# Edge sums kept node by node: 128-place selections loaded, 256-wide rows streamed, tables stored from the sums

**Profile.** The page is one execution under the profiler, slowest core; times in us unless marked ns, Lnnn a source line. Parts: engine busy times, 40 slices in busy tenths (PEclk is TensorE's granted clock), DMA queues, the critical chain, the costliest instruction groups (busy, mean ns, idle before and its releaser), DMA issues. The chain is left out here.

```text
span 6076.3 us, 61102 instructions
## 1 busy us (share of the span) xinstructions
PE 4582.2 (75%) x21274; PEld 4041.6 (67%) x21275; DVE 1730.0 (28%) x5295; ACT 1081.6 (18%) x3416; POOL 3390.7 (56%) x3535
## 2 busy tenths in 40 slices
PE   6787777777777777798987777777677777774999
PEld 5667666666666666675656666666566666673666
DVE  7863333333211111143452111111311111133434
ACT  6802222222222222212231000000200000001221
POOL 0027777776677777700006777777277777743222
PEclk9995555555655555578985555555755555565999
DMA  2143333333333333300003333333233333325231
GB/s 66 37 94 96 105 105 105 105 105 97 113 105 105 105 105 105 105 8 21 0 23 112 105 105 105 105 105 104 71 105 105 105 105 105 105 70 169 63 98 50
DMA packets 275292, 547.56 MB, mean 90 GB/s; under 512 B 86114, under 2 KB 161107, under 8 KB 275009
## 3 DMA queue, kind: packets, MB, share of 16 engines
q0 software_dynamic: 168496, 457.67, 26.1%
q1 hardware_dynamic: 100246, 79.87, 4.3%
q10 hardware_dynamic: 6268, 6.40, 0.3%
HBM read 485.00 MB, written 61.69 MB: 90 GB/s over the span
## 5 line engine op out<-in xcount | busy, mean ns | idle before, releaser
L505 POOL DMA_INDIRECT WORK<-tab,SRC x3328 | 3179.6, 955 | 1875.7 <-issue 1012.2
L692 PE MATMUL PSA<-XIN,WORK 128*128 128x64 f32 x11648 | 2668.3, 424 | 1024.9 <-DMA WORK<-tab,SRC 756.6
L692 PEld LDWEIGHTS PSA<-XIN,WORK 128*128 128x128 f32 x11648 | 2538.6, 331 | 1155.1 <-DMA WORK<-tab,SRC 831.7
L1316 DVE TENSOR_TENSOR ACC<-ACC,PSA 128x128 f32 x832 | 238.7, 287 | 2750.7 <-PE PSA L692 2750.7
L959 ACT ACTIVATE XIN<-XIN,NRM 128x64 f32<-128x64 f32 x1456 | 386.8, 336 | 776.5 <-DVE XIN L1299 709.3
L692 PE MATMUL PSA<-XT,WORK 128*128 128x64 f32 x1664 | 381.5, 424 | 127.8 <-DMA WORK<-tab,SRC 105.0
L692 PEld LDWEIGHTS PSA<-XT,WORK 128*128 128x128 f32 x1664 | 362.8, 331 | 146.2 <-DMA WORK<-tab,SRC 119.7
L1299 DVE TENSOR_TENSOR XIN<-IOTA,DST 128x256 f32<-128x256 int16 x728 | 300.8, 414 | 76.0 <-issue 49.9
L642 PE MATMUL PSA<-ACC 128*49 128x128 f32 x1664 | 203.2, 274 | 47.9 <-ACT ACC L926 47.9
L883 PE MATMUL PSA<-ACC,WORK 128*128 128x256 f32 (+1 forms) x1024 | 223.2, 380 | 6.1 <-ACT WORK L1097 6.1
L642 PEld LDWEIGHTS PSA<-ACC 128*49 128x49 f32 x1664 | 179.9, 124 | 71.4 <-issue 71.3
(11 more groups left out here) (246 smaller groups left out, 3069.0 us busy)
## 6 DMA issues: line engine op xcount, KB each, us to landing
WORK<-tab,SRC POOLq DMA_INDIRECT x3328, 2.7
tab<-WORK SPq DMA_DIRECT2D x196, 128.0 KB, 1.8
ACC<-in_L_ffn_w SPq DMA_DIRECT2D x16, 1024.0 KB
slots_x<-FILL SPq DMA_DIRECT2D x4, 2080.0 KB, 22.4
ACC<-slots_x SPq DMA_DIRECT2D x8, 910.0 KB
before_y<-X SPq DMA_DIRECT2D x1, 6272.0 KB, 24.0
X<-in_x ACTq DMA_DIRECT2D x1, 6144.0 KB
out_x<-X SPq DMA_DIRECT2D x1, 6144.0 KB
```

What stands on the lines that cost most here:

```text
L505: po.indirect_dma_start(out=ROWS[c % (RS_ * Q)][:, 0:width], out_offset=None, in_=tab[:, :], in_offset=bass.IndirectOffsetOnAxis(ap=SRC[:, ...
L692: last = pe.matmul(PS[KC * h + c][:, 0:W], rows[:, c * P:(c + 1) * P], chosen[:, j * W:(j + 1) * W], start=(j == 0), stop=(j == Q - 1))
L1316: return ve.tensor_tensor(both, both, two[:, :, 0:W], ALU.add)
```

**Starting point.**

| what | value |
|---|---|
| three runs, us | 6080.28 (median), 6074.54, 6082.21 |
| profiled execution: its own time, and the span of its profile | 6078.04 us, 6076.3 us |
| PE busy | 4582.2 us, 75% of the span |
| PE weight loads busy | 4041.6 us, 67% |
| GpSimd (POOL) busy | 3390.7 us, 56% |
| VectorE (DVE) busy | 1730.0 us, 28% |
| ScalarE (ACT) busy | 1081.6 us, 18% |

**Computes.**

```python
def _gcn_layer(x, W, b, src, dst, norm, n_nodes):          # first graph block, two rounds
    xt = x @ W
    msg = xt[src] * norm[:, None]
    agg = jax.ops.segment_sum(msg, dst, num_segments=n_nodes)
    return jax.nn.relu(agg + b)
...
norm = edge_weight * jax.lax.rsqrt(deg_out[src] * deg_in[dst] + EPS)
h6 = _gcn_layer(h5_all, W6, b6, src, dst, norm, N_NODES)
h7 = _gcn_layer(h6, W7, b7, src, dst, norm, N_NODES)
out = h7 @ Wp + bp
...
def gcn_conv(h, W, b):                                     # second graph block, two rounds
    m = (h @ W)[src] * norm[:, None]
    return jax.ops.segment_sum(m, dst, num_segments=n) + b
x1 = gcn_conv(x, W1, b1)
x1 = x1 / jnp.maximum(jnp.linalg.norm(x1, axis=-1, keepdims=True), 1e-12)
x2 = gcn_conv(x1, W2, b2)
...
x = x + gnn(layernorm(x)); x = x + ffn(layernorm(x))       # twice, with other weights
```

**Change tried.** Selections become 128 edges by 128 places (a place is the node's number modulo 128, and a group's window of 64 nodes may lie over two tiles), TensorE loads the selection and streams the gathered rows, 256 wide, and the sums stand in ACC with nodes on partitions. VectorE adds them in two halves of 64 partitions. Where a dense product follows, each tile of sums is transposed on TensorE and copied out of PSUM (by ScalarE, in the third round by VectorE). Tables three and four are staged in ACC itself, so the transposes of each node's own row fall away. Some per-tile VectorE work moves into the rounds (`between`), the norms of round two are put on by VectorE rather than ScalarE, the squares of the third round move from VectorE to ScalarE, the clearing of ACC moves from GpSimd to ScalarE at the start, and the one-hots of the source nodes are 64 and 98 wide rather than 128 and 49. The gathers are as they were.

```diff
+LOW = 64
+HIGH = NP // LOW
 NPW = NP + W
 HB = 8
 NBT = NC // HB
-FIRST = NBT // 4
-assert FIRST + NT < NBT
+FIRST = NBT - 2 * NT
+assert FIRST > 0
...
-        SEL = [XIN[:, k * Q * W:(k + 1) * Q * W] for k in range(7)] + [XT[:, 0:Q * W]]
-        SELX, SELD, DEGS = (XT[:, k * Q * W:(k + 1) * Q * W] for k in (1, 2, 3))
+        WB, WC = WBC[:, 0:KC * D], WBC[:, KC * D:2 * KC * D]
+        REL = WBC[:, 0:EC]
+        DOX = NRM[0:LOW, 0:HIGH * 4]
+
+        SEL = [v[:, k * Q * P:(k + 1) * Q * P] for v, n in ((XIN, 3), (XT, 2)) for k in range(n)]
+        SELX = XT[:, 2 * Q * P:3 * Q * P]
+        SELD, DEGS = XIN[:, 3 * Q * P:3 * Q * P + Q * W], XT[:, 3 * Q * P:3 * Q * P + Q * W]
+        NS = len(SEL)
+        assert NS > AHEAD
...
+        def sums(t):
+            return ACC[:, t * D:(t + 1) * D]
+
+        def turned(n):
+            return 2 if n == 1 else BK
+
+        def slot_f(t, n):
+            return PS[8 - turned(n) + t % turned(n)][:, 0:D]
+
+        def slot_p(t):
             return PS[t % BK][:, 0:D]
 
-        def own(j):
-            return PSA[:, (4 + KC * (j % 2)) * 512:(4 + KC * (j % 2 + 1)) * 512]
-
-        def slot_8(t):
-            return PS[t % 8][:, 0:D]
-
-        def node_tile(t, c):
-            return ACC[:, c * NPW + t * P:c * NPW + (t + 1) * P]
+        def slot_d(t):
+            return PS[3 + t % 3][:, 0:D]
...
-                        sp.dma_start(tab[t * P:(t + 1) * P, 0:D], stage(t)).then_inc(s_st[b], 16)
+                        sp.dma_start(tab[t * P:(t + 1) * P, 0:D], sums(t) if k >= TAB3 else stage(t)).then_inc(s_st[b], 16)
...
-            po.wait_ge(s_metad, 32)
-            po.wait_ge(s_dgt, 1)
-            po.wait_ge(s_var, 1)
-            po.memset(SUMS[:, :, :], 0.0).then_inc(s_accz, 1)
...
-            clear_behind(s_u2)
+            clear_behind(s_tt)
...
-            def product(chosen, q, h):
-                for j in range(Q):
-                    rows = ROWS[q * Q + j]
-                    for c in range(KC):
-                        last = pe.matmul(PS[KC * h + c][:, 0:W], rows[:, c * P:(c + 1) * P],
-                                         chosen[:, j * W:(j + 1) * W], start=(j == 0), stop=(j == Q - 1))
+            def product(chosen, tiles, h):
+                for j, rows in enumerate(tiles):
+                    last = pe.matmul(PS[h][:, 0:D], chosen[:, j * P:(j + 1) * P], rows[:, 0:D],
+                                     start=(j == 0), stop=(j == Q - 1))
                 return last
...
-                    product(SEL[g % RS_], g % RS_, g % 4).then_inc(s_p, 1)
+                    product(SEL[g % NS], ROWS[g % RS_ * Q:(g % RS_ + 1) * Q], g % 4).then_inc(s_p, 1)
...
-            def tile_products(tiles, w, slot, slots, used, taken):
-                for t in tiles:
-                    if t >= slots:
-                        pe.wait_ge(taken, t - slots + 1)
+            def turn_sums(t, n):
+                if t >= turned(n):
+                    pe.wait_ge(s_ft, NT * n + t - turned(n) + 1)
+                for c in range(KC):
+                    last = pe.transpose(slot_f(t, n)[:, c * P:(c + 1) * P], sums(t)[:, c * P:(c + 1) * P], IDN[:, :])
+                last.then_inc(s_tt, 1)
+
+            def tile_products(w, used, taken, n):
+                for t in range(BK - 1):
+                    turn_sums(t, n)
+                for t in range(NT):
+                    if t + BK - 1 < NT:
+                        turn_sums(t + BK - 1, n)
+                    pe.wait_ge(s_ft, NT * n + t + 1)
+                    if t >= BK:
+                        pe.wait_ge(taken, t - BK + 1)
                     for c in range(KC):
-                        last = pe.matmul(slot(t), node_tile(t, c), w[:, c * D:(c + 1) * D],
+                        last = pe.matmul(slot_p(t), FT[t % BK][:, c * P:(c + 1) * P], w[:, c * D:(c + 1) * D],
                                          start=(c == 0), stop=(c == KC - 1))
                     last.then_inc(used, 1)
...
-            def own_rows(tiles, k, n):
-                for t in tiles:
-                    pe.wait_ge(s_put, NT * k + t + 1)
-                    if t % 4 == 0 and t >= 8:
-                        pe.wait_ge(s_tc, ND * n + t // 4 - 1)
-                    for c in range(KC):
-                        last = pe.transpose(own(t // 4)[:, c * 512 + t % 4 * P:c * 512 + (t % 4 + 1) * P],
-                                            stage(t)[:, c * P:(c + 1) * P], IDN[:, :])
-                    last.then_inc(s_tr, 1)
...
-            tile_products(range(NT), WA, slot_8, 8, s_u2, s_a2)
+            tile_products(WA, s_u2, s_a2, 0)
...
+                    if i + 2 < NI:
+                        turn_sums(t + 2 * U, 1)
+
+            pe.wait_ge(s_w, 48)
+            for t in range(2 * U):
+                turn_sums(t, 1)
...
-            own_rows(range(NT), TAB3, 0)
-            pe.wait_ge(s_tc, ND)
             sum_edges(2)
             pe.wait_ge(s_w2, 64)
-            tile_products(range(2 * U), WA, slot_l, BK, s_u5, s_a5)
-            for i in range(NI):
-                own_rows(range(U * i, U * (i + 1)), TAB4, 1)
-                if i + 2 < NI:
-                    tile_products(range(U * (i + 2), U * (i + 3)), WA, slot_l, BK, s_u5, s_a5)
+            tile_products(WA, s_u5, s_a5, 2)
             pe.wait_ge(s_a5, NT)
-            pe.wait_ge(s_tc, 2 * ND)
             sum_edges(3)
-            tile_products(range(NT), WB, slot_8, 8, s_u6, s_a6)
+            tile_products(WB, s_u6, s_a6, 3)
...
-                    last = ac.activation(HIW[:, k * NT:(k + 1) * NT], HI[:, k * NT:(k + 1) * NT], ACT.Copy,
+                    last = ac.activation(LOWW[:, k * LOW:(k + 1) * LOW], LO[:, k * LOW:(k + 1) * LOW], ACT.Copy,
                                          scale=EW[:, c:c + 1])
...
-            def scale_selection(layer, g):
-
-                if layer:
-                    ac.wait_ge(s_sel, g + 1)
-                else:
-                    ac.wait_ge(s_nm, g + 1)
+            def scale_selection(g):
+
+                ac.wait_ge(s_nm, g + 1)
                 for j in range(Q):
-                    part = SEL[g % RS_][:, j * W:(j + 1) * W]
+                    part = SEL[g % NS][:, j * P:(j + 1) * P]
                     last = ac.activation(part, part, ACT.Copy, scale=NRM[:, Q * g + j:Q * g + j + 1])
                 last.then_inc(s_scl, 1)
+
+            def copy_turned(into, t, n):
+
+                ac.wait_ge(s_tt, NT * n + t + 1)
+                ac.activation(into, by_block(slot_f(t, n)), ACT.Copy).then_inc(s_ft, 1)
...
+            for m in range(NT + BK - 1):
+                if m < NT:
+                    if m >= BK:
+                        ac.wait_ge(s_u2, m - BK + 1)
+                    copy_turned(by_block(FT[m % BK]), m, 0)
+                t = m - BK + 1
+                if t < 0:
+                    continue
...
-            for g in range(NGR):
-                scale_selection(1, g)
...
-            def own_sums(t, n):
-                if t % 4 == 3 or t == NT - 1:
-                    j, w = t // 4, (t % 4 + 1) * P
-                    ac.wait_ge(s_tr, NT * n + t + 1)
-                    ac.activation(SUMS[:, :, j * 512:j * 512 + w], by_block(own(j))[:, :, 0:w], ACT.Copy)\
-                        .then_inc(s_tc, 1)
-
             for t in range(NT):
                 ac.wait_ge(s_xn, t + 1)
...
-                own_sums(t, 0)
 
             def lengths(i):
+                for u in range(U):
+                    t = U * i + u
+                    ac.wait_ge(s_a5, t + 1)
+                    last = ac.activation(TU[:, u * D:(u + 1) * D], HID[i % 2][:, u * D:(u + 1) * D], ACT.Square,
+                                         accum_out=SSQ[:, t:t + 1])
+                last.then_inc(s_sq, 1)
...
-                    ac.activation(stage(t), HID[i % 2][:, u * D:(u + 1) * D], ACT.Copy, scale=NRV[:, t:t + 1])\
+                    ac.activation(sums(t), HID[i % 2][:, u * D:(u + 1) * D], ACT.Copy, scale=NRV[:, t:t + 1])\
...
-                onehots(HI, S_HI, b, NT).then_inc(s_hh, 1)
-                onehots(LO, S_LO, b, P).then_inc(s_hs, 1)
-                t = b - FIRST
-                if 0 <= t <= NT:
-                    if not t:
-                        ve.wait_ge(s_x, 32)
-                    settle()
-                    if t < NT:
+                onehots(LO, S_LO, b, LOW).then_inc(s_hs, 1)
+                onehots(HI, S_HI, b, HIGH).then_inc(s_hh, 1)
+                if b == FIRST:
+                    ve.wait_ge(s_x, 32)
+                if b >= FIRST:
+                    t, turn = divmod(b - FIRST, 2)
+                    if not turn:
                         step(ve.bn_stats(STATS[:, 6 * t:6 * t + 6], X[:, t * D:(t + 1) * D]))
-                    if t:
-                        step(ve.bn_aggr(MV[:, 2 * t - 2:2 * t], STATS[:, 6 * t - 6:6 * t]))
+                    else:
+                        settle()
+                        step(ve.bn_aggr(MV[:, 2 * t:2 * t + 2], STATS[:, 6 * t:6 * t + 6]))
...
```

(203 more changed lines are left out.)

144 lines of the change are left out of this document (69 added, 75 removed).

**Predicted.** GpSimd's gathers were taken to bound the rounds, unchanged, so time would change only between them: 60 - 18 - 25 - 10 + 10 = 17 us slower than 6080, so 6097 us; predicted 6095 us, range 6050 to 6150 us.

**Outcome.** Run time went up by 1.5%.

The changed kernel takes 6172.63 us (median; 6162.52 to 6177.19) against 6079.71 us before: 1.0152 times as long, with an interval of 1.0141 to 1.0164. Its profiled execution has a span of 6177.2 us, 100.9 us more than before.

A forecast was written before the change was run, and what follows sets the result against it.

The forecast's parts named there:

- GpSimd sets the pace of the rounds: In the four rounds: gathers take 5.04 us a group of four, the change leaves them alone, rounds do not get shorter.
- VectorE work moved into the rounds may disturb the gathers a little; I allow 10 us: In the rounds: per-tile VectorE work moved there might slow GpSimd's gathers, counted as 10 us added.
- TensorE would need up to 4.2 us a group: In the rounds: eight 256-wide entries at half clock take about 4.2 us at most, under the gathers' 5.04 us.
- The transposes were put at 20 us in each of three places: After rounds one, two and four: two added transposes a tile on TensorE cost about 20 us each, 60 us in all.
- the table's staging and stores were to save 18 us: Ahead of round three: 23.6 us of work moves into the round, the table's stores then limit, 18 us saved.
- Between rounds three and four 25 us were to be saved: Squares and the own-row transposes' wait for the scaled tiles (25.1 us idle) leave TensorE's queue, 25 us saved.
- up to the end of round one 10: At the start: the changed one-hots of the source nodes may give 10 us.

**Why the prediction was wrong.**

The forecast was 6095 us, from a sum of 17 us slower, with a range of 6050 to 6150 us; the kernel became 92.9 us slower, 6172.63 us. That it became slower was forecast, but for another reason: the sum put its loss into the transposes between the rounds, and outside rounds two to four the kernel gained 16.9 us. That the direction came out right is luck.

The main cause of the outcome is the 0/1 selection that VectorE makes for each group of 512 edges. It reads two tensors in SBUF, and while it runs it can hold up GpSimd's gathers, which set the pace. Made from one tensor and a per-partition scalar in rounds two to four, with the norms of round two put on by the same instructions, the kernel took 6088.94 us instead of 6172.63.

- GpSimd sets the pace of the rounds, and the change leaves its gathers alone: right as to the pace, and the reason why the loss counts in full. The instructions of the gathers are the same, but they are not left alone. Every microsecond by which a gather is stretched lengthens the round; rounds two to four went from 1043 to 1088, 1081 and 1078 us.
- "VectorE work moved into the rounds may disturb the gathers a little; I allow 10 us": this is the step that failed. The rounds two to four lost 117.8 us, and most of it not to the work that was moved. I looked at VectorE's busy time, which stayed well under the 5.04 us that a group's four gathers take, and not at what its instructions do to the gathers while they run. The selection grew from 0.42 to 0.68 us, in round two a second instruction of 0.69 us for the norms stands behind it, and neither falls in a fixed place any more. Of the 127.3 us by which gathers of these rounds are stretched (9.7 before), 110.7 were lost waiting for a selection, 14.8 for the norms' instruction, which the change had moved to VectorE, and 1.8 for the moved per-tile work. That it is mainly the second tensor shows in rounds three and four: 1081.2 and 1077.7 us with the change, 1075.8 and 1067.8 with the selections split into four instructions that still read two tensors, 1054.2 and 1048.0 with four that read one.
- The Trainium skill, page "SBUF — State Buffer", section "Who interferes with whom", states that "A DVE instruction with two SBUF inputs contends with a GpSimd instruction that reads SBUF". The traces agree for these gathers: in 373 of the 396 that are stretched, the loss is the time from 0.11 to 0.13 us after the gather's start to the end of such an instruction. The additions, with one input in PSUM, held up none of them.
- The sign of it stood in the trace of before: in round one, 186 gathers were stretched, 23.5 us in all, 147 of them beside an instruction that multiplies two SBUF tensors (128x256). In the other rounds the selection cost only 3.0 to 3.4 us, and I took that for a property of the instruction. It was a property of where it fell: in the kernel before, with one more instruction put ahead of it so that it started 0.45 us later, rounds three and four grew by 12 us each.
- TensorE would need up to 4.2 us a group and so stay under the 5.04 us of its four gathers: right, 3.68 us near the half clock and 1.99 at the full one. What I missed is that its changing pace could reach GpSimd through the place of VectorE's instructions: the addition of a group's sums, which the next selection follows, comes 2.25 to 4.04 us after the group's rows have landed, where it was 3.92 almost every time. That the changing pace is what moves the selections is read from the traces; no run held the clock still.
- The transposes were put at 20 us in each of three places, 60 us in all, which was too dear in two of them: the stretches after rounds one and four grew by 9.3 and 9.5 us. After round two the products ended 18.9 us later, as forecast. There the table's staging and stores were to save 18 us and saved 11.3, from 37.6 to 26.3 us, so the stretch grew by 9.2 us where the sum said 2.
- Between rounds three and four 25 us were to be saved, and 34.0 were; up to the end of round one 10, and it was 10.9, of which 7.8 came before the first gather, where the forecast had put all of it. Without the disturbed gathers the kernel would have been about 17 us faster (an estimate: 100.9 us between the two profiled executions less the 117.8 of the rounds), where the sum without its 10 us for them said 7 us slower.

**What to carry to other kernels.**

Where GpSimd's gathers set the pace, look at every VectorE instruction in the loop for what it reads as well as for how long it takes: two tensor inputs in SBUF can cost the gathers time even when VectorE is idle for most of the group. A comparison with one value a row can be written with that value as a per-partition scalar; here that gave back 83.7 us. It does not take the loss away altogether, so count again afterwards. A loop without loss may owe it to where its instructions happen to fall, so count the stretched instructions and their offsets in the old trace before changing anything that shifts them, TensorE's speed included.

**What was not expected of the hardware.**

A gather is open to this only early: in round four of the changed kernel none was stretched by a selection that began between 0.3 and 0.7 us after the gather's start (76 selections), and selections that began in its first 0.3 us (35) stretched it by 0.41 to 0.62 us on average (by tenths of a microsecond); from 0.7 us on the next gather is the one that is hit.

The one-tensor selections with a per-partition scalar still stretched about 90 gathers of round four by 7.8 us in all, 0.09 us each, where four two-tensor instructions stretched 137 by 27.6 us. An instruction of 384 columns with one SBUF tensor and a per-partition scalar, 0.59 us long, put into the kernel before, held 42 of the 44 gathers that came to that early point while it ran until it ended. The same page and section of the Trainium skill say that an instruction with at most one SBUF input does not contend outside the two-port modes. Whether the scalar column counts as a second input here, or these instructions run in such a mode, no run tells, so this is neither borne out nor refuted.

With half as many TensorE instructions of four times the columns, the granted clock in rounds two to four went from a steady 0.50 to a mean of 0.78, and the rounds gained nothing by it.
